# Squares of s and the partial rows of the distance moved from VectorE to ScalarE in a two-layer graph network

### What does this kernel compute?

```python
s = x @ w_se.T + b_se                        # 3 numbers per node
sq = jnp.sum(s * s, axis=-1)
dist = sq[:, :, None] + sq[:, None, :] - 2.0 * jnp.einsum('bnd,bmd->bnm', s, s)
A = jnp.exp(-dist) * mask
msg = jax.nn.relu(x @ w_msg.T + b_msg)
x_nmp = jnp.einsum('bnm,bmd->bnd', A, msg)
```

### What does the change do?

`square_s` and its two calls are gone. ScalarE's `bias_s` now writes each half twice from the same bank: once with the bias, once with bias and square. The two `vt` operations of `operands` move to `hi_rows` on ScalarE, behind the copy of the high part, as an activation with a scale and a bias per row. Semaphores are the same, except that ScalarE now waits for its own copy before the `vt` operations.

```diff
-                    if n == NS - 3:
-                        square_s(0)
...
                 nc.scalar.activation(ss[0:SR, h, :], pP[h][0:SR, :], ACT.Identity, bias=bse[:, :]).then_inc(s_r, 1)
+                nc.scalar.activation(ss[SQ:SQ + SR, h, :], pP[h][0:SR, :], ACT.Square, bias=bse[:, :]).then_inc(s2_r, 1)
...
             nc.scalar.copy(vhi[:, :].bitcast(F32R), pP[h][0:LR, :]).then_inc(vh_r, 1)
+            act.wait_ge(vh_r, 2 * b + h + 1)
+            for k in range(2):
+                nc.scalar.activation(vt[:, k, :], vhi[:, :], ACT.Identity, scale=rows[:, 3 * k:3 * k + 1],
+                                     bias=rows[:, 3 * k + 2:3 * k + 3]).then_inc(vt_r, 1)
...
             nc.vector.tensor_tensor(vlo[:, :], pP[h][0:LR, :], vhi[:, :], ALU.subtract).then_inc(vl_r, 1)
-            nc.vector.tensor_scalar(vt[:, 0, :], vhi[:, :], rows[:, 0:1], rows[:, 2:3], ALU.mult, ALU.add).then_inc(vt_r, 1)
-            nc.vector.tensor_scalar(vt[:, 1, :], vhi[:, :], rows[:, 3:4], rows[:, 5:6], ALU.mult, ALU.add).then_inc(vt_r, 1)
...
-        def square_s(b):
-
-            for h in range(2):
-                v.wait_ge(s_r, 2 * b + h + 1)
-                if not first(b):
-                    v.wait_ge(v_m, 2 * b - 1 + h)
-                nc.vector.tensor_tensor(ss[SQ:SQ + SR, h, :], ss[0:SR, h, :], ss[0:SR, h, :], ALU.mult).then_inc(s2_r, 1)
...
-                if nxt and n == 12:
-                    square_s(b + 1)
```

More of the change, by code:

```diff
@@ L552, in _ @@
             def _(v):
-                (nodes_early, square_s, operands, low_msg, mask, weights_low, first_gate_weights,
+                (nodes_early, operands, low_msg, mask, weights_low, first_gate_weights,
                  nodes_late) = nodes_vector(v)
@@ L1596, in late @@
             norm(B - 1, NT - 1)
-        return early, square_s, operands, low_msg, mask, weights_low, FIRST_GATE, late
+        return early, operands, low_msg, mask, weights_low, FIRST_GATE, late
     def tensor(pe):
```

### What does the profiler show before the change?

How to read it: one execution, slowest core, us unless ns; L and a number is a source line. 1 busy time by engine, 2 the same in 40 slices (tenths; PEclk the granted TensorE clock), 3 DMA queues, 4 the chain that set the end, 5 groups by cost and what they waited for, 6 DMA issues and landing times. The chain is left out here.

```text
span 383.2 us, 4512 instructions; the slowest of 8 cores (371.5 to 383.2 us)
## 1 busy us (share of the span) xinstructions
PE 346.1 (90%) x1565; PEld 274.2 (72%) x1565; DVE 296.6 (77%) x535; ACT 145.8 (38%) x245; POOL 37.0 (10%) x59
## 2 busy tenths in 40 slices
PE   2989956997999999979997999998899979999992
PEld 0455755885888888648984687787788858878882
DVE  2328648899887788899989967897867777786885
ACT  1366836153437133330256742316323432331211
POOL 1122000000023002300000000000000000000343
PEclk9999957688888888867889999999899989999997
DMA  7999860000068705503635512101312221010110
GB/s 202 256 315 296 269 231 2 0 0 2 27 95 143 147 1 82 82 2 73 220 107 188 182 57 82 41 15 48 104 43 82 84 82 56 15 41 27 44 42 27
DMA packets 23311, 36.52 MB, mean 95 GB/s; under 512 B 2328, under 2 KB 15128, under 8 KB 23288
## 3 DMA queue, kind: packets, MB, share of 16 engines
q1 hardware_dynamic: 19144, 30.65, 25.8%
q0 software_dynamic: 3856, 5.51, 9.0%
q10 hardware_dynamic: 288, 0.08, 0.1%
HBM read 26.79 MB, written 4.19 MB: 81 GB/s over the span
## 5 line engine op out<-in xcount | busy, mean ns | idle before, releaser
L83 PE MATMUL f_pY<-Dhi,whi 128*128 128x512 f32 x140 | 63.1, 451 | 6.0 <-DVE Dlo L632 3.6
L83 PE MATMUL f_pY<-Dlo,whi 128*128 128x512 f32 x140 | 61.9, 442 | 0.0
L83 PE MATMUL f_pY<-Dhi,wlo 128*128 128x512 f32 x140 | 61.8, 442 | 0.0
L83 PEld LDWEIGHTS f_pY<-Dhi,whi 128*128 128x128 f32 x140 | 31.4, 225 | 13.6 <-issue 4.5
L1470 DVE TENSOR_TENSOR E<-E,adj 128x512 f32<-128x512 f32 x32 | 22.2, 693 | 20.8 <-ACT E L1323 20.8
L466 ACT CAST Dhi<-Dt 128x1036 fp32r<-128x1036 f32 x18 | 18.3, 1056 | 51.4 <-DVE Dt L689 22.4
L83 PEld LDWEIGHTS f_pY<-Dlo,whi 128*128 128x128 f32 x140 | 31.4, 225 | 6.8 <-issue 0.5
L83 PEld LDWEIGHTS f_pY<-Dhi,wlo 128*128 128x128 f32 x140 | 31.4, 224 | 6.5
L83 PE MATMUL f_pY<-Ahi,msgh 128*128 128x512 f32 x64 | 27.1, 424 | 5.5 <-DVE Alo L1476 5.4
L1359 ACT ACTIVATE th<-rz 128x512 f32<-128x512 f32 x16 | 10.1, 632 | 56.1 <-DVE rz L1498 56.1
L632 DVE TENSOR_TENSOR Dlo<-Dt,Dhi 128x1036 fp32r<-128x1036 f32 x18 | 21.4, 1234 | 6.7 <-ACT Dhi L466 6.7
(11 more groups left out here) (237 smaller groups left out, 818.1 us busy)
## 6 DMA issues: line engine op xcount, KB each, us to landing
adj<-in_adjT SPq DMA_DIRECT2D x32, 256.0 KB, 2.9
w<-in_l_w SPq DMA_DIRECT2D x10, 512.0 KB, 12.5
even<-in_conv_w SPq DMA_DIRECT2D x2, 1152.0 KB, 19.7
x<-in_x SPq DMA_DIRECT2D x4, 512.0 KB, 19.1
odd<-in_conv_w SPq DMA_DIRECT2D x2, 1024.0 KB, 20.4
y<-xlo POOLq DMA_DIRECT2D x4, 512.0 KB, 6.4
n_x<-x_scratch SPq DMA_DIRECT2D x16, 128.0 KB, 2.4
out<-outt SPq DMA_DIRECT2D x16, 128.0 KB, 2.0
```

Of the source, the lines that this page charges most:

```text
L83: last = nc.tensor.matmul(out, a, b, start=start and k == 0, stop=stop and k == len(steps) - 1)
```

### How long did it take before?

| | |
|---|---|
| median of 3 runs | 384.63 us (384.36 to 387.59) |
| the profiled execution | 385.0 us, its span 383.2 us on the slowest core (core 4) |
| TensorE (PE) busy | 346.1 us, 90% of the span |
| VectorE (DVE) busy | 296.6 us, 77% |
| ScalarE (ACT) busy | 145.8 us, 38% |
| GpSimd (POOL) busy | 37.0 us, 10% |
| spans of the 8 cores | 371.5 to 383.2 us |

### What was expected?

VectorE, busy nearly without a break late in graph 0's convolution, was taken to set the rest by its order. Gains of 3.2 us there and 1.5 us at the change of graphs took 384.6 to 379.9 us, range 377.0 to 382.8 us.

### Faster or slower?

New time over old: 0.972, so faster.

| | before | after |
|---|---|---|
| median of the runs taken together (6 each) | 387.3 us (384.36 to 387.91) | 376.94 us (374.6 to 381.28) |
| ratio, 95% interval | | 0.972 (0.966 to 0.979) |
| the profiled execution | 385.0 us, span 383.2 us (core 4) | 378.04 us, span 376.2 us (core 2) |
| spans of the 8 cores | 371.5 to 383.2 us | 367.6 to 376.2 us |
| granted clock, mean of each core | 0.89 to 0.98 | 0.96 to 0.98 |

The kernel is faster by 2.8% by the ratio and by 10.4 us by the medians; its time lies 0.06 us beyond the fast end of the range. The clock row is needed to read this: in the profiled execution of before, cores 0, 1, 4 and 5 had a lower clock than the others, from long ahead of the place of the change.

What follows compares the result with a forecast made beforehand.

Steps and rivals of the forecast that it cites:

- the base: Measured time of the kernel before, 384.6 us, from which the prediction subtracted its 4.7 us to reach 379.9 us.
- the prediction's own 4.7 us: Whole predicted gain: 3.2 us for graph 0 plus 1.5 us at the change of graphs.
- side case of 377.5 us: Graph 0, late convolution: if TensorE's clock, 0.61 and 0.59 after its stop, comes back as well, about 377.5 us.
- VectorE's order sets the gain at graph 0: Late in graph 0's convolution: VectorE loses 3.5 us of squares and partial rows, less 0.3 us waiting on ScalarE.
- TensorE's stop costs more than its own length: Ahead of graph 0's matmul of the rows: 2.5 us stop, then clock 0.61 and 0.59 over ten microseconds.
- 1.5 us at the change of graphs: Where TensorE idles, from 265 us: VectorE's shorter graph 1 list gains 1.5 us, under 3.5 because of waits on ScalarE.
- A slower kernel through ScalarE: In-order ScalarE delays tanh, exponentials and high parts by about 2.5 us more work per graph; about 389 us, slower chance 0.04.

### Why was the prediction wrong?

It forecast 384.6 to 379.9 us, a gain of 4.7 us; measured were 387.3 and 376.94 us, 10.4 us.

**The main cause.** When all cores had their full clock (a mean granted clock above 0.93), the change was worth 4.7 us in repeated runs on one chip and 2.7 us on another. The rest of the 10.4 us, 5.7 us or more, is that the first runs of before stood above the time that their program takes at the full clock. The change's own part comes from VectorE. It had 3.4 us less to do ahead of the first low half of A that TensorE's gathering waits for, and its list there had almost no gap, so that everything behind came earlier by nearly as much: on two full-clock cores with the same start, the first of these low halves began at 188.03 us before and 184.63 us after. The ends of full-clock cores moved by 4.7 us in the two profiled executions (314.5 to 309.8 us after the first convolution matmul, medians). About 3 us of this were there at the first low half of A; the others came at the change of graphs, below.

**The step that failed: the base.** The prediction took its sum off 384.6 us as if that time belonged to the program. In the profiled execution four of eight cores had a granted clock of 0.81 in the convolution, from about 70 to 205 us, far ahead of the change, and ended 318.1 us after their first convolution matmul, the four others 314.5 us (medians). In repeated runs of the kernel before on one chip, all cores at the full clock gave 381.5 us, and some cores low gave 384.5 us. All first runs of before took 384.4 to 387.9 us, and with three more of them the median itself went from 384.6 to 387.3 us; nearly all of after came out at the full clock. With 381.5 us as the base the prediction's own 4.7 us would have given 376.8 us, and 376.94 us were measured. A lower clock accounts for 3 us of the 5.8 us from 381.5 to 387.3 by these runs, though on another chip two executions with low cores were no longer than the rest (381.0 against 380.8 us). What made the first runs of before another 2.8 us longer stays open, as there is no record by core of them.

Whether the change itself makes the low clock rarer was not settled: it was seen in 21 of 47 executions of before and its copy in the repeats, and in 2 of 18 of the whole change in all, but on one chip alone in 2 of 12 against 0 of 7. With only the squares or only the partial rows moved it was seen in 4 and 5 of 10.

The trace of before held the numbers for this. The prediction read 0.61 and 0.59 as the price of the stop, without asking why the windows ahead of it stood at 0.81. A fall behind the stop is there, on full-clock cores too (core 3 went from 1.00 to 0.59), but it lasts some microseconds and the 0.81 over 100. The prediction's side case of 377.5 us, if the clock came back, was the nearest by luck: it meant the clock behind the stop, and what came back was that of the whole convolution.

**VectorE's order sets the gain at graph 0: right.** It counted 3.5 us of operations less 0.3 us for waits; ahead of the first low half of A 2.8 us came in the median of the cores of one chip, and 3.4 us on a core where VectorE had no wait. With the partial rows alone moved, TensorE's stop stayed at 3.7 us or more and the kernel still took 378.1 us at full clocks against 381.5 us.

**TensorE's stop costs more than its own length: wrong.** The prediction held that the stop ahead of the matmul of the rows cost more than its 2.5 us, as the clock fell behind it, though it did not count on getting this back. With the squares alone moved, the stop was gone there and the time fell by only 0.7 us at full clocks. TensorE then stood 3.9 us at the messages, where it needs VectorE's list to be done; its clock fell to 0.50 there, and VectorE lost 1.29 us to the slow message matmuls. Here the wait of the engine that is ahead was not time to be won; it moved to the next point at which TensorE needs VectorE. The Trainium skill (Perfetto Trace Analysis, Optimizing Scalar/DVE Operations) says that work may be given to ScalarE when VectorE is saturated; the trace agrees, with VectorE busy 4.9 of 5 us in the windows behind the squares, and ScalarE 0.4 and 1.6.

**1.5 us at the change of graphs: too much for its reason, and near the total by luck.** The prediction counted 1.5 us for VectorE's shorter list in graph 1. The longest wait for the low half of A, which stands there, shrank from 2.2 to 1.8 us: 0.4 us. The stretch from the last matmul of graph 1's rows to the last low half of A nevertheless went from 98.3 to 96.5 us in the medians of the full-clock cores of the two profiled executions. The rest of that is TensorE's clock: behind the wait it fell to 0.50 on 5 of 8 cores of an unchanged copy, and on 1 to 3 of 8 with the change, and such a core loses about 1.5 us (in the copy core 4, at a granted clock of 0.69 in the five microseconds behind the wait, took 98.4 us for the stretch, and core 0, at 1.00, 96.9 us). Why it fell on fewer cores stays open: with graph 1 left as before, and the wait at 2.2 us again, it fell on 2 of 8. The time was then no longer than with the whole change (376.95 against 378.05 us on the same chip).

**A slower kernel through ScalarE: did not come.** The prediction feared about 2.5 us more work per graph for ScalarE. It was 4.7 us (9.5 us in all, 145.8 to 155.3 us busy), since partial rows cost it 0.81 us apiece, half as much again as VectorE; but it had the room.

### What carries over to other kernels?

Take the gain of moved work from the list of the engine that is behind, between the change and the next point where the other engine waits for it, and not from the other engine's idle time, which here only moved. Before subtracting anything from a measured time, look at the granted clock of every core ahead of the change, and take the base from a core, or an execution, that has the clock which the other side will have. Two savings on the same list can be worth more together than apart, when each alone is partly eaten by one and the same wait (0.2 and 1.6 us apart and 2.8 us together, at the first low half of A).

### What was not expected of the hardware?

- A lower granted clock came to neighbouring cores in pairs: in every execution in which cores were below 0.93, they were 0 and 1, 2 and 3, 4 and 5, or 6 and 7, one to three pairs of them, on one die or both. In the profile of before it stood at 0.81 for over 100 us, with matmuls of 512 columns starting 0.26 us apart, against 0.23 us at 1.00. The Trainium skill (TensorE: Matmul & The Clock Gate, Seeing it yourself) tells of a current limit that takes a whole die to 13/16 of the clock; 0.81 agrees with that share, but here two cores of a die had it and the other two had not.
- TensorE's clock can stand at 0.50 right where it has to catch up: with the squares alone moved it stood still for 3.9 us, and the next five microseconds were at 1.2 GHz, with work waiting. At the change of graphs, in the unchanged copy, one and the same wait of 2.2 us was followed by such a fall on 5 cores and by none on 3.
- ScalarE's multiply and add with a scale and a bias by row took 807 ns on 16 x 512, VectorE's 525 ns; its square from PSUM and VectorE's square from SBUF took about the same, 681 and 678 ns.
